# Self-attention's first-half projections moved into the last cross-attention unit, and its pair loop reordered

### What does this kernel compute?

```python
x = x + _L0_xattn_ref(_layernorm(x, axis=-1), ctx_1024, L0_xattn_Wq, L0_xattn_Wk, L0_xattn_Wv, L0_xattn_Wo)
x = x + _L0_attn_ref(_layernorm(x, axis=-1), L0_attn_qkv_w, L0_attn_qkv_b, L0_attn_out_w, L0_attn_out_b)
x = x + _L0_ffn_ref(_layernorm(x, axis=-1), L0_ffn_gate_w, L0_ffn_gate_bias, L0_ffn_w1, L0_ffn_w3, L0_ffn_w2, ...)
...
# _L0_attn_ref: 16 heads of 16, 64 tokens of a batch, a bias that falls with distance
scores = jnp.einsum('bhid,bhjd->bhij', q, k) / scale
scores = scores + _alibi_bias(N_HEADS, seq_len, M_SLOPE, x.dtype)[None]
attn = jax.nn.softmax(scores, axis=-1)
```

### Which lines change?

A `Front` of tiles is laid over wq, wkT and sT once these are free. The weights of query, key, value and output and the bias table are loaded into it from the first block. The layer-norm root of the first seven token tiles moves from unit slot NU + 1 to NU - 2; the normalisation of the first four tiles to NU - 1; their transposes, three of the four query and key products and the copies out of them to NU, the fourth to NU + 1. In the second block the values of the first half come first, then two pairs of scores, then the second half's transposes, values, a third pair of scores and the second half's products. VectorE scores three pairs and sums two before its loop; ScalarE takes the first exponential ahead of the second half's values, and exponentials ahead of `take_oT`. GpSimd adds the output bias in place between the pairs. The diff, cut:

```diff
+            sp.dma_start(front.bqk[:], bqk_d).then_inc(front_in, 16)
+            sp.dma_start(front.diag[:], diag_d).then_inc(front_in, 16)
+
+            sp.wait_ge(qk_ps, 2 * NB)
+            sp.dma_start(front.wqk, WqkT.rearrange("(t p) n -> p t n", p=P)).then_inc(front_in, 16)
+            sp.dma_start(front.wvs, WV.rearrange("(t p) n -> p t n", p=P)).then_inc(front_in, 16)
+            sp.dma_start(front.woT, WoT.rearrange("(t p) n -> p t n", p=P)).then_inc(front_in, 16)
+            sp.wait_ge(sub_done, NC * (NU - 1) + 12)
+            for e in range(2):
+                sp.dma_start(front.alibi[T * e:T * e + T, :], alibi_d).then_inc(alibi_in, 16)
+            sp.wait_ge(front_in, 80)
...
+            def take_front_q(o):
+                act.wait_ge(fqk_ps, o + 1)
+                act.activation(front.qT[:, o, :], ps_front(o), ACT.Identity, bias=front.bqk[:, o:o + 1]
+                               ).then_inc(fq_ready, 1)
+
+            def take_front_k(o, heads):
+                act.wait_ge(fkbias_ready, 1)
+                act.wait_ge(fqk_ps, 3 + o)
+                for j in heads:
+                    act.activation(front.kd[:, o, j, :], ps_front(2 + o), ACT.Identity, bias=front.kbias[:, o, j:j + 1],
+                                   scale=front.diag[:, j:j + 1]).then_inc(fk_ready, 1)
...
-                if u0 == NU + 1 and c == 1:
+                if u0 == NU - 2 and c == 10:
                     roots(2, slice(0, NT - 1))
+                if u0 == NU and c == 3:
+                    act.wait_ge(fxnT_ps, 1)
+                    for t in range(KT):
+                        act.activation(front.xnT[:, t, :], ps_s[:, 2 * t, :], ACT.Copy).then_inc(fxnT_ready, 1)
+                if u0 == NU and c in (6, 8):
+                    take_front_q(c // 2 - 3)
+                if u0 == NU and c in (10, 11):
+                    take_front_k(0, range(2 * c - 20, 2 * c - 18))
+                if u0 == NU + 1 and c == 5:
+                    take_front_k(1, range(4))
...
-                if u0 == NU + 1 and c == 1:
-                    dve.wait_ge(x1_stats_ready, NT - 1)
-                    means(range(NT - 1))
-                    inverse_roots(2, range(NT - 1))
...
+                if u0 == NU - 2 and c == 9:
+                    dve.wait_ge(x1_stats_ready, NT - 1)
+                    means(range(NT - 1))
+                if u0 == NU - 2 and c == 12:
+                    inverse_roots(2, range(NT - 1))
+                if u0 == NU - 1 and c in (4, 6, 8, 10):
+
+                    dve.wait_ge(q_ps, NB)
+                    k = c // 2 - 2
+                    dve.tensor_scalar(front.xn[:, k, :], x1[:, k, :], mv[:, k, 0:1], lnt[:, 2, k:k + 1], ALU.subtract,
+                                      ALU.mult).then_inc(fxn_ready, 1)
+                if u0 == NU - 1 and c == 12:
+                    dve.wait_ge(front_in, 80)
+                    dve.tensor_tensor(front.kbias[:], front.bqk[:, 2:4].unsqueeze(2).to_broadcast([P, KT, 4]),
+                                      front.diag[:].unsqueeze(1).to_broadcast([P, KT, 4]), ALU.mult
+                                      ).then_inc(fkbias_ready, 1)
...
+            def make_front(n):
+
+                if n == 0:
+                    pe.wait_ge(front_in, 80)
+                    pe.wait_ge(fxnT_ready, KT)
+                if n == 3:
+                    pe.wait_ge(fq_ready, 1)
+                for t in range(KT):
+                    last = pe.matmul(ps_front(n), front.wqk[:, t, P * n:P * n + P], front.xnT[:, t, :], start=t == 0,
+                                     stop=t == KT - 1)
+                last.then_inc(fqk_ps, 1)
...
+                if u0 == NU and c == 2:
+
+                    pe.wait_ge(s_ready, NC * NU)
+                    for t in range(KT):
+                        for k in range(NT // 2):
+                            pe.wait_ge(fxn_ready, k + 1)
+                            last = pe.transpose(ps_s[:, 2 * t, P * k:P * k + P], front.xn[:, k, P * t:P * t + P], ident[:])
+                    last.then_inc(fxnT_ps, 1)
                 if weighed(u0) and c >= LAG:
                     weigh(u0 - 1, c - LAG)
+                if u0 == NU and c in (5, 7, 9):
+                    make_front(c // 2 - 2)
+                if u0 == NU + 1 and c == 4:
+                    make_front(3)
...
         @block.sync
         def _(sp):
-            sp.dma_start(wqk[:], WqkT.rearrange("(t p) n -> p t n", p=P)).then_inc(wqk_in, 16)
-            sp.dma_start(bqk_s[:], bqk).then_inc(wqk_in, 16)
-            sp.dma_start(diag[:], diag_d).then_inc(wqk_in, 16)
+            sp.dma_start(bv[:], bV).then_inc(wv_in, 16)
             sp.dma_start(bout[:], bo.partition_broadcast(P)).then_inc(bout_in, 16)
-            sp.dma_start(wvs[:], WV.rearrange("(t p) n -> p t n", p=P)).then_inc(wv_in, 16)
-            sp.dma_start(bv[:], bV).then_inc(wv_in, 16)
-            for e in range(2):
-                sp.dma_start(alibi[T * e:T * e + T, :], alibi_d).then_inc(wv_in, 16)
-            sp.dma_start(woT[:], WoT.rearrange("(t p) n -> p t n", p=P)).then_inc(wrest_in, 16)
...
-            pool.wait_ge(xn_ready, NT // 2)
-            pool.memset(vd[:], 0.0).then_inc(zeros_set, 1)
-            pool.wait_ge(bout_in, 16)
-            for n in range(NT):
-                pool.tensor_tensor(x1b[:, n, :], x1[:, n, :], bout[:], ALU.add).then_inc(x1b_ready, 1)
+            for h in range(2):
+                pool.memset(vd[:, 8 * h:8 * h + 8], 0.0).then_inc(zeros_set, 1)
+
+            def add_bout(tiles):
+                pool.wait_ge(bout_in, 16)
+                pool.wait_ge(xn_ready, NT // 2)
+                for n in tiles:
+                    pool.tensor_tensor(x1[:, n, :], x1[:, n, :], bout[:], ALU.add).then_inc(x1b_ready, 1)
...
-            expert_weights(0, 0)
             shift(0)
             shift(1)
+            expert_weights(0, 0)
+            normalise(0)
+            add_bout(range(2))
+            shift(2)
             for i in range(NT):
-                normalise(i)
-                if i + 2 < NT:
-                    shift(i + 2)
+                if i + 1 < NT:
+                    normalise(i + 1)
+                if i + 3 < NT:
+                    shift(i + 3)
+                if i < NT // 2 - 1:
+                    add_bout(range(2 * i + 2, 2 * i + 4))
...
             values(0)
             values(1)
+            take_xnT()
             split_weights(0, 0)
+            exp(0)
+            act.wait_ge(zeros_set, 2)
             values(2)
             values(3)
-            exp(0)
-            take_q(1, 0)
             exp(1)
-            take_q(1, 1)
-            take_k(1, 0)
-            act.wait_ge(wv_in, 64)
+            take_q(0)
+            take_q(1)
+            take_k(0)
+            act.wait_ge(wv_in, 16)
             for i in range(NT):
                 take_prT(i)
                 if i == NT - 1:
                     split_xnT(0)
                     split_xnT(1)
-                take_oT(i)
                 if i + 2 < NT:
                     exp(i + 2)
+                take_oT(i)
...
-            take_k(0, 1)
             scores(0)
+            dve.wait_ge(xnT_ps, 1)
+            dve.tensor_copy(xnT[:, 0, 512:1024], ps_c[:, 0, :]).then_inc(xnT_ready, 1)
             scores(1)
+            sums(0)
+            scores(2)
+            sums(1)
+            take_k(1)
             for i in range(NT + 1):
-                if i < NT:
-                    sums(i)
-                if i == 0:
-                    take_k(1, 1)
-                if i + 2 < NT:
-                    scores(i + 2)
+                if 1 <= i < NT - 1:
+                    sums(i + 1)
                 if i >= 1:
                     residual(i - 1)
+                if i + 3 < NT:
+                    scores(i + 3)
...
-            transpose_xn(0, 0, ps_a[:, 0:2])
             def make_qk(n):
+
                 for t in range(KT):
-                    last = pe.matmul(ps_qk(n), wqk[:, t, P * (n % 4):P * (n % 4) + P],
-                                     xnT[:, t, 512 * (n // 4):512 * (n // 4) + 512], start=t == 0, stop=t == KT - 1)
+                    last = pe.matmul(ps_qk(n), front.wqk[:, t, P * n:P * n + P], xnT[:, t, 512:1024], start=t == 0,
+                                     stop=t == KT - 1)
                 last.then_inc(qk_ps, 1)
-
-            pe.wait_ge(wqk_in, 48)
-            pe.wait_ge(xnT_ready, 1)
-            pe.wait_ge(xnT_act_ready, 1)
-            for n in range(4):
-                make_qk(n)
-            transpose_xn(0, 1, ps_c)
...
+                            tokens = front.xnT[:, t, T * b:T * b + T] if n < 2 else xnT[:, t, T * b:T * b + T]
                             last = pe.matmul(ps_b[T * o:T * o + T, n % 2, P * (b % 4):P * (b % 4) + P],
-                                             xnT[:, t, T * b:T * b + T], wvs[:, t, P * o:P * o + P],
+                                             tokens, front.wvs[:, t, P * o:P * o + P],
```

(136 more changed lines are left out.)

18 lines of the change are left out of this document (2 added, 16 removed).

### What does the profiler show before the change?

How to read it: one execution, slowest core, us unless ns; L and a number is a source line. 1 busy time by engine, 2 the same in 40 slices (tenths; PEclk the granted TensorE clock), 3 DMA queues, 4 the chain that set the end, 5 groups by cost and what they waited for, 6 DMA issues and landing times. The chain is left out here.

```text
span 1631.6 us, 27418 instructions
## 1 busy us (share of the span) xinstructions
PE 1590.4 (97%) x8976; PEld 1272.8 (78%) x8976; DVE 1196.4 (73%) x1734; ACT 991.7 (61%) x1675; POOL 938.8 (58%) x606
## 2 busy tenths in 40 slices
PE   8999999999999999999999999999999997889999
PEld 6687788778777887777877887788778774568888
DVE  4877776777677777787777777777787886775555
ACT  4666666666566666665666666766666663553332
POOL 2756665766565766666656666665666655541120
PEclk9999999999999999999999999999999999999999
DMA  6111110202010101111111111111111002001110
GB/s 212 61 40 43 40 43 12 71 12 70 12 57 26 46 33 43 33 49 35 49 33 45 37 40 43 40 43 39 43 40 42 20 1 76 27 1 59 39 39 26
DMA packets 59609, 70.13 MB, mean 43 GB/s; under 512 B 3776, under 2 KB 58320, under 8 KB 59472
## 3 DMA queue, kind: packets, MB, share of 16 engines
q1 hardware_dynamic: 59472, 68.42, 13.4%
HBM read 67.36 MB, written 1.05 MB: 42 GB/s over the span
## 5 line engine op out<-in xcount | busy, mean ns | idle before, releaser
L281 POOL TENSOR_TENSOR pT_lo<-pex,pT_hi 128x512 fp32r<-128x512 f32 (+1 forms) x416 | 592.1, 1435 | 258.6 <-ACT pT_hi L350 257.3
L344 ACT ACTIVATE sT<-ps_s 128x512 f32<-128x512 f32 (+1 forms) x416 | 248.1, 596 | 443.0 <-DVE smax L485 342.1
L448 DVE TENSOR_TENSOR acc<-acc,pex 128x512 f32<-128x512 f32 (+1 forms) x352 | 372.5, 1058 | 0.2
L485 DVE TENSOR_TENSOR smax<-ps_s,smax 128x512 f32<-128x512 f32 (+1 forms) x352 | 241.7, 687 | 155.9 <-PE ps_s L568 149.5
L568 PE MATMUL ps_s<-qk_hi,ctxT_hi 128*128 128x512 f32 (+1 forms) x832 | 336.8, 405 | 3.7 <-issue 2.7
L582 PE MATMUL ps_o<-pT_hi,ctx_hi 128*128 128x512 f32 (+1 forms) x832 | 333.0, 400 | 5.6 <-POOL pT_lo L281 5.3
L582 PE MATMUL ps_o<-pT_lo,ctx_hi 128*128 128x512 f32 (+1 forms) x832 | 329.6, 396 | 0.0
L568 PE MATMUL ps_s<-qk_lo,ctxT_hi 128*128 128x512 f32 (+1 forms) x832 | 328.9, 395 | 0.0
L568 PE MATMUL ps_s<-qk_hi,ctxT_lo 128*128 128x512 f32 (+1 forms) x832 | 328.4, 395 | 0.0
L582 PE MATMUL ps_o<-pT_hi,ctx_lo 128*128 128x512 f32 (+1 forms) x832 | 326.8, 393 | 0.0
L474 DVE TENSOR_TENSOR pex<-sT,ps_m 128x512 f32<-128x512 f32 (+1 forms) x416 | 280.1, 674 | 9.8 <-PE ps_m L602 5.8
(11 more groups left out here) (168 smaller groups left out, 1790.7 us busy)
## 6 DMA issues: line engine op xcount, KB each, us to landing
ctx_raw<-in_ctx_dram SPq DMA_DIRECT2D x64, 384.0 KB, 3.7
ctxT_raw<-in_ctxT_dram SPq DMA_DIRECT2D x48, 384.0 KB, 4.1
w_raw<-in_experts_dram SPq DMA_DIRECT2D x10, 768.0 KB, 4.7
ctxT_raw<-in_ctxT_dram SPq DMA_DIRECT2D x16, 449.0 KB, 3.5
ctx_raw<-in_ctx_dram SPq DMA_DIRECT2D x16, 65.0 KB
wq<-in_Wq_dram SPq DMA_DIRECT2D x2, 512.0 KB, 6.2
wkT<-in_WkT_dram SPq DMA_DIRECT2D x2, 512.0 KB, 7.1
wv<-in_Wv_dram SPq DMA_DIRECT2D x1, 1024.0 KB, 7.3
```

Source lines behind the costliest of these rows:

```text
L281: pool.tensor_tensor(pT_lo[0:w, m0 % NH_, :], pex[0:w, m0 % NP_, :], pT_hi[0:w, m0 % NH_, :].bitcast(F32), ALU.subtract).then_inc(lo_done, 1)
L344: act.activation(sT[0:w, c, :], ps_s[0:w, BANK[c], :], ACT.Copy).then_inc(s_ready, 1)
L448: dve.tensor_tensor(acc[0:wk, :], q, p, ALU.add).then_inc(acc_done, 1)
L485: dve.tensor_tensor(smax[0:w, :], ps_s[0:w, BANK[c], :], before, ALU.max).then_inc(max_done, 1)
```

### How long did it take before?

| | before |
|---|---|
| median of 3 runs | 1636.04 us (1635.96 to 1636.04) |
| the profiled execution | 1633.48 us |
| its span | 1631.6 us |
| TensorE (PE) matmul busy | 1590.4 us (97%) |
| VectorE (DVE) busy | 1196.4 us (73%) |
| ScalarE (ACT) busy | 991.7 us (61%) |
| GpSimd (POOL) busy | 938.8 us (58%) |
| mean granted TensorE clock | 0.994 |

### What happened to the run time?

Run time went down by 0.98%.

| | before | after |
|---|---|---|
| median | 1636.0 us (1634.01 to 1636.04) | 1617.91 us (1617.66 to 1619.04) |
| the profiled execution, its span | 1633.48 us, 1631.6 us | 1618.12 us, 1616.3 us |
| mean granted TensorE clock of it | 0.994 | 0.998 |
| first VectorE or TensorE row of the second block | 1373.87 us | 1373.23 us |
| first scores of TensorE | 1391.22 us | 1376.90 us |

The kernel became faster: the ratio is 0.9902, with a 95% interval of 0.989 to 0.9914. The ratio stands for 16.0 us (14.1 to 18.0). The medians differ by 18.1 us, a little more than that, since three of the four executions of before lie at 1636.0 us and one at 1634.0. The spans of the two profiles differ by 15.3 us, because the profiled execution of before is one of its quicker ones (1633.48 us).

A forecast was written before the change was run, and what follows sets the result against it. Expert matmuls fill TensorE to the end, so an earlier start ends the kernel earlier; VectorE bounds the pair loop before them. 12 + 2.4 - 2, called about 13 us less, gave 1623 us, 8 in 10 between 1616 and 1629.

The forecast's parts named there:

- First scores 13.7 us earlier in the block: Second block's front: without the wait for weights, first half's products and transposes, first scores start near 1377.6 instead of 1391.2 us.
- Key copies that end 12 us earlier: Second block, before VectorE's loop: the remaining front work ends at about 1396 us instead of 1408.1, 12 us earlier.
- A pair done ahead saves 2.4 us: Second block's pair loop: three pairs scored before it instead of two, saving about 2.4 us of a VectorE-bound loop.
- 2 us charged for the moved work: Last unit: about 8.5 us of transposes and products moved into TensorE, partly into its idle stretches, charged at 2 us.
- A loop that goes by VectorE: Second block's pair loop: VectorE sets its pace, busy 29.87 of 34 us.
- The slower ending: Last unit and loop: root and normalisation stall TensorE, moved 8.7 us hide nowhere, loop starts no sooner; 1641 us, slower 0.04.

### Why was the prediction right, and where its terms were off?

The main cause of the gain is that the first token half's transposes, its query and key products, the copies out of them and the wait for their weights no longer stand ahead of the second block's first scores: TensorE does this work in the last cross-attention unit, where it had room. First scores come 3.7 us behind the block's start and not 17.4. With that work put back alone the kernel took 1629.5 us, 11.5 us more than the changed kernel's 1617.9; before took 1636.0. Some 3 us of the 11.5, by an estimate from the rows, can belong to the way the work was put back, in which TensorE waited 4.15 us for a copy that stood late in ScalarE's list. The rest of the gain is the new order of the pair loop: with the old order put back alone the kernel took 1626.3 us, 8.4 us more. By the ratios to the executions of before beside them, the two parts are worth 10.5 and 6.5 us. With both put back it took 1636.6 us, as slow as before (1.0011 of it, 0.9999 to 1.0022).

The prediction of 1623 us had the direction and the mechanism; the measured time lies near the low end of its range, 1616 to 1629. It expected the key copies, which end the front of the block, 12 us earlier, 2.4 us more from a pair scored ahead, and a loss of 2 us by the moved work. That is 12.4 us, which it called about 13. By the two profiles, up to the first expert matmul, the three came to 8.5, 5.3 and a gain of 0.6: 14.4 us. The errors of the first two, 3.5 us too much and 2.9 too little, nearly cancel, so that the forecast came this near is in part luck. Term by term:

- **First scores 13.7 us earlier in the block: right.** They came 17.4 us after the block's start before and 3.7 us after it now (1373.23 to 1376.90). The work that was expected to leave left, and nothing took its place. Inside the 13.7 two parts were named wrongly: the wait for the weights was put at 3.3 us, which is the transfer, where TensorE waited 1.99; and the second half's transposes, 1.0 us, stood in this stretch too and now stand behind the first scores.
- **Key copies that end 12 us earlier: 3.5 us too much.** They ended 8.5 us earlier in the block, 9.1 us with the block's earlier start. From first scores to the copies' end the sum had 18 us and the profile shows 22: a wait of 2.2 us for VectorE's copy of the second half's transposes was not priced, and the second half's values took 5.4 us at a granted clock of 0.91, not 3.7. The wait began with three normalisations that took 4.2 us while GpSimd cleared the value tile; before, the clearing had waited for the normalisations at the block's start. With the clearing held back they took 1.1 us, the wait 1.3 and the values 3.8, and the first expert matmul came 2.7 us earlier in the block. The kernel then took 1616.3 us, which is not clear of noise.
- **A pair done ahead saves 2.4 us: mis-sized, 5.3 us.** From the key copies' end to the first expert matmul the stretch shrank from 42.7 to 37.4 us. The term counted VectorE's work for a pair. It left out that in the old order the second pair's sum stands behind the key copies and another pair's scores, so that TensorE waited 3.5 us for the second pair: its transposes began 6.3 us behind the copies' end before and 2.6 us now, which is 3.6 of the 5.3 us. The other 1.7 lie behind it, where TensorE ran for a while at the lower of its two clock levels: transposes of 1.97 us for 1.04. In the profile of the kernel with the moved work and the old order that part was larger. Of 8.7 us up to the first expert matmul, 3.6 were the late second pair and 5.1 lay behind it at a granted clock of 0.81; with idle matmuls, whose result nothing reads, put into two of its waits the clock was 1.00 and the 5.1 us were gone, though the idle matmuls themselves cost 1.5. The profile at 0.81 is of that kernel's slowest execution, 1628.1 us; its quickest took 1622.95 at a mean granted clock of 0.998.
- **2 us charged for the moved work: right for the work, wrong for the block.** Against the kernel with the work put back, the last unit and its tail grew by about 1.8 us (from the transposes of the unit's maxima to the next block 40.7 us, against 39.0). The sum put the early root and normalisation at nothing, and they shorten the same stretch by 2.0 us: it took 41.0 us before, and 39.0 with the work put back and the root still early. The last output product ran at full clock, 3.72 us there and 3.62 in the changed kernel, and not 5.41 at 0.83; an earlier wait of 1.20 us became 0.29. The second block starts 0.6 us earlier than before, not 2 us later; 0.2 of that was gained in this stretch.
- **A loop that goes by VectorE: not contradicted.** GpSimd's adds of the output bias lie on the chain of waits of the changed kernel; without them it took 1618.3 us, no less.
- **The slower ending did not come.** In it the square root's table loads and the moved work would stall the last unit and the loop would start no sooner, for 1641 us, a price that was not worked out. The root's two table loads (1.28 us each) now stand some 70 us ahead of where the root was, the second block started 0.6 us earlier all the same, the moved work cost 1.8 us, and the loop did start earlier.

Up to the first expert matmul the profiles differ by 14.4 us: 0.6 from the earlier block, 13.7 from the first scores, less 5.2 that the way from there to the key copies' end grew by, and 5.3 from the loop. In the rest 0.9 us more are gained: in the 51 us behind that matmul the granted clock was 0.89 and then 0.94 before and is 1.00 and then 0.96 now. That makes the 15.3 us by which the profiles' ends differ; the medians differ by 18.1 because the profiled execution of before was 2.5 us quicker than its median. Such differences go with the clock: 17 further executions of before spread from 1631.4 us (granted clock 0.994) to 1638.0 (0.989), where the four of the changed kernel lie between 1617.7 and 1619.0 (0.997 or 0.998). The prediction took the profiled execution's clock as given, apart from one product.

The Trainium skill, TensorE: Matmul & The Clock Gate, HAM oscillation, says that a kernel whose matmul bursts are separated by waits can fall back to the lower clock over and over. The profiles agree: transposes of 1.97 us behind a wait of 3.50 us, and of 1.04 us where the wait was filled. That the wait alone decides it is not shown, as the unfilled kernel also ran once at 0.998.

### What carries over to other kernels?

Before a block that cannot start its long TensorE work, look for the neighbouring stretch in which another engine sets the pace: here 8.7 us of transposes and products cost 1.8 us in a unit whose pace was VectorE's. When a pipeline is filled, carry the second item as far ahead as the first: a single late item cost 3.6 us here, and in the profiled executions the lower clock for some microseconds behind it. And a chain of waits names what was last, not what was needed: the adds on it could be left out without a gain in the time. When work is put back for a test, look at what it now waits for, since a list that was put together anew can bring a wait of its own.

### What did the hardware show that was not expected?

- **GpSimd's clearing held VectorE's normalisations.** Three of 128 by 256 took 4.16 us beside two clearing writes of together 3.69 us, and 1.06 us with the writes held back; VectorE's row ends 0.5 us after the clearing does. The Trainium skill, SBUF — State Buffer, Who interferes with whom, says that a VectorE `tensor_scalar` in its two-port mode and a GpSimd instruction lock each other out for a whole instruction. The trace agrees, with a mean of 1.39 us each for 0.35; no row shows the mode itself.
- **The granted clock of a stretch moved with small changes of order, and between executions.** In the profiles of the pair loop it was 1.00 in the new order, 0.81 in the old and, with nine idle matmuls more, 1.00 again, while whole executions of the old order with the moved work ranged from 0.991 (1628.1 us) to 0.998 (1622.95 us). Work added to TensorE made the kernel no slower there: the medians were 1624.5 us with the idle matmuls and 1626.3 us without, with ranges that overlap.
